# Phase rows in four slots, filter stores in four pieces, and projection weights one channel tile a pack, in a convolution and attention kernel

## The chip, the cores and the metric

The kernel runs on the eight cores of one Trainium2 chip. Each core works on its own two images of a batch of 16 and does not talk to the others. The metric is device microseconds of the slowest core. Below, PE is TensorE, DVE is VectorE, ACT is ScalarE, POOL is GpSimd and SP is SyncE, which here only issues DMAs.

## The reference, cut to what matters

Two layers with a residual around each; x is (16, 512, 64, 64).

```python
def layer0(x):                                # x: group-normalized, b c h w
    key = softmax(einsum('bchw,oc->bohw', x, K_w) + K_b, over the pixels)        # 49 maps
    f = einsum('bcn,bnk->bck', x, key)                                          # one 7x7 filter per image and channel
    f = einsum('bcij,oc->boij', f, conv0_w) + conv0_b
    f = relu((f - mean) * rsqrt(var + eps) * ln_w + ln_b)
    f = einsum('bcij,oc->boij', f, conv1_w) + conv1_b
    return depthwise_conv(x, f, pad 3)        # every channel with its own 7x7 filter
def layer1(x):                                # x: group-normalized, b c n
    A = WA x + bA;  B = softmax(WB x + bB, over m);  V = softmax(WV x + bV, over m)
    return WR ((A B^T) V) + bR
x = x + layer0(group_norm(x));  x = x + layer1(group_norm(x))
```

## The kernel before, in words

Everything is written by hand, engine by engine, with semaphores between them. What stands in a queue is executed in the order of the program; a wait holds everything behind it on that engine.

The 512 channels are four tiles (CT) of 128 partitions. For each of the two images a core first splits the normalized pixels into a high and a low float16 part and stores them, sorted by phase, in DRAM (`normalized`). It computes logits, softmax and the filters, and then comes the stretch that the change touches: the depthwise convolution.

The convolution goes over 32 packs (`for k in range(PACKS)`) of 16 channels; 8 packs make a tile (PPT). For one pack four engines work in a row:

- SP fetches the pack's phase rows, 288 KB, into a slot of XS (`fetch_x`, issued on line 535). There are X_RING = 3 slots, so `fetch_x(k)` waits on `pack_done` until PE is through with pack k - 3. Ahead of the loop it issues the first three.
- SP fetches the filters for two packs at a time with 8 DMAs of 60 KB (`fetch_filters`, line 548) into RAW or TW. It waits on `toep_ready` for the builds of the packs whose slot it takes. A filter is first spread over its record on chip by DVE (`spread_taps`, line 1322; tile 2 behind the build of pack 4, tile 3 behind the build of pack 10), then stored to DRAM by SP (`store_filters`, line 554), and only then fetched. Tile 0 is stored ahead of the loop, tiles 1, 2 and 3 at the head of packs 1, 6 and 15 (FR_STORE_AT), each with one DMA of 1 MB. `store_filters` waits for the taps. `fetch_filters` for the first pack of a tile waits for that tile's store.
- DVE builds the pack's Toeplitz matrices with four copies (`build`, line 1350) into one of two places, alternately in TW and N. It waits for the filters and for PE to be done with the pack two before.
- PE runs 72 matmuls (line 1668) into one of four banks. It waits for the phase rows, for the build, and for ACT to have emptied the bank.
- ACT scales the result into one of two slots of YS (`ys_ready`, line 973) and stores it to DRAM (`convolved`, line 977). It may not write into a slot until the store of two packs before has landed.

The result goes back into the image: after packs 6 and 9 for tile 0, 14 and 17 for tile 1, 22 and 25 for tile 2 (`Y_FIRST`, `Y_SECOND`) ACT issues four DMAs each that bring `convolved` back into YN (`fetch_y`, line 963). DVE and POOL then each add two of four column groups to X (lines 1361 and 722); DVE does its part behind the build of packs 13, 21 and 29. Behind the builds of packs 14 and 15, 22 and 23 it measures the sums, and statistics of the tile follow: a root on ACT (line 833) and `scale_out` on DVE (from line 1105) behind the builds of packs 19 and 27. After pack 31 the projections of layer 1 start on PE (line 1694).

The weights of these projections (W1f, 768 KB, and WR, 256 KB) are loaded at the end of SP's pack 17 (lines 588 and 589). DVE splits W1f into two float16 parts behind the builds of packs 19 and 20 (lines 1402 and 1405). The part of N where W1f lands serves until pack 8 as room for the bias (line 1201 and on).

SP's loop over the packs is the place of most of the change. In the kernel before it reads, cut to its order:

```python
for k in range(PACKS):
    if k in FR_STORE_AT: store_filters(...)                 # 1 MB, waits for the taps
    if k % PAIR == 0 and ahead < PACKS: fetch_filters(ahead // PAIR)   # 8 DMAs for packs k+2 and k+3
    if k >= X_RING: fetch_x(k)                              # waits for PE's pack k - X_RING
    if k == 2 * PPT + 1: load W1f; load WR
```

Of the kernel before, what the change touches and what calls it, by code (L numbers as in the profile page):

```python
# [26 lines left out]
F32 = mybir.dt.float32  # L27
# [5 lines left out]
P = 128  # L33
# [4 lines left out]
CT = C // P  # L38
K = 7
KK = K * K  # L40
# [8 lines left out]
PACK = CHUNK // PIX  # L49
PC = GC * PACK  # L50
PACKS = C // PC
PPT = P // PC
# [12 lines left out]
XROW = 2 * XPART  # L65
# [7 lines left out]
K_SCALE = 256.0  # L73
W_SCALE = 32.0
F_SCALE = 8.0
X_RING, R_RING, T_RING, Y_RING, B_RING = 3, 3, 2, 2, 4
OUTS = CT * CHUNKS
O_RING, O_LEAD = 8, 5
XS_SIZE = 4096
LAST_OUT = 2  # L80
RAW_SLOTS = 6
NR = 4
# [9 lines left out]
HIGHS_AT = {2 * PPT + 3 + m: (m,) for m in range(CHUNKS)} | {  # L92
    3 * PPT + 4 + m: (CHUNKS + 2 * m, CHUNKS + 2 * m + 1) for m in range(CHUNKS // 2)}

FR_STORE_AT = (1, 6, 15)
SPREAD_TAPS_AT = {4: 2, 10: 3}
SHARED, LOWS_MEANWHILE, LOWS_EARLY = CHUNKS + 2, 2, 2
assert LOWS_EARLY + 3 * LOWS_MEANWHILE >= CHUNKS and SHARED + 2 * LOWS_MEANWHILE <= (CT - 2) * CHUNKS
# [64 lines left out]
def conv_attention_program(nc, x, KwT, Kb, c0T, c0b, lnw, lnb, c1T, c1b, w1T, b1, WRT, bR, out):  # L163
    with ExitStack() as ctx:
        def sb(name, shape, dt):
            return ctx.enter_context(nc.sbuf_tensor(name, shape, dt))
# [20 lines left out]
        S_AT, S_RING = PHASED, 2  # L187
# [3 lines left out]
        W1f = N[:, (CT - 1) * PHASED:(CT - 1) * PHASED + 2 * CT * QKV].bitcast(F32).rearrange("p (t k) -> p t k", t=CT)  # L191
# [47 lines left out]
              arena[:, tail:tail + 2 * CHUNK].bitcast(F32), arena[:, tail + 2 * CHUNK:tail + 4 * CHUNK].bitcast(F32)]  # L239

        XN1 = [N[:, CT * PHASED - (r + 1) * 2 * CHUNK:CT * PHASED - r * 2 * CHUNK].bitcast(F32) for r in range(NR)]
        xs_used = X_RING * PACK * XROW
        assert xs_used + 2 * CT * KK <= XS_SIZE

        FH, FL = (XS[:, k:k + CT * KK].rearrange("p (t k) -> p t k", t=CT) for k in (xs_used, xs_used + CT * KK))

# [21 lines left out]

        MX4 = F1
        MX, MC, DG = sb("MX", [P, KK], F32), sb("MC", [P, 1], F32), sb("DG", [P, KK], F32)  # L270
        SE, RD = sb("SE", [P, KK], F32), sb("RD", [P, KK], F32)
        SCR = F0[:, :, :].rearrange("p t k -> p (t k)")[:, 0:C // GC]

        SC, RSC = sb("SC", [P, CT], F32), sb("RSC", [P, CT], F32)
# [189 lines left out]
        def _(sp):  # L464
# [29 lines left out]
            def image(i, more):  # L494
# [36 lines left out]
                def fetch_x(k):  # L531

                    if k >= X_RING:
                        sp.wait_ge(pack_done, i * PACKS + k - X_RING + 1)
                    sp.dma_start(bass.AP(XS, k % X_RING * PACK * XROW, [[XS_SIZE, P], [XROW, PACK], [1, XROW]]),
                                 bass.AP(ND, k * PC * NROW, [[XROW, P], [GC * NROW, PACK], [1, XROW]])
                                 ).then_inc(xs_in[k % X_RING], 16)
# [13 lines left out]
                def store_filters(t, c0, c1, signal):  # L551

                    sp.wait_ge(fr_ready, (i * CT + t + 1) * SH)
                    sp.dma_start(bass.AP(FRD, (t * P + c0) * SREC, [[SREC, c1 - c0], [1, SREC]]),
                                 bass.AP(N, c0 * CT * NROW + S_AT + t % S_RING * SREC, [[CT * NROW, c1 - c0], [1, SREC]])
                                 ).then_inc(signal, 16)

                for k in range(X_RING):
                    fetch_x(k)

                store_filters(0, 0, PAIR * PC, fr_first_stored)
# [6 lines left out]
                    for h in range(2):  # L568
                        sp.dma_start(filters_in_slot(0, 1, g, h), filters_stored(0, 1, g)).then_inc(raw_first, 16)
                for k in range(PACKS):  # L570
                    if k in FR_STORE_AT:
                        store_filters(FR_STORE_AT.index(k) + 1, 0, P, fr_stored[FR_STORE_AT.index(k) + 1])
                    ahead = k + PAIR
                    if k == 0:
                        fetch_filters(0)
                        sp.wait_ge(fr_stored[0], (i + 1) * 16)
                        apart(sp)
                    if k % PAIR == 0 and ahead < PACKS:
                        if ahead % PPT == 0:

                            sp.wait_ge(fr_stored[ahead // PPT], (i + 1) * 16)
                            apart(sp)
                        fetch_filters(ahead // PAIR)
                    if k >= X_RING:
                        fetch_x(k)

                    if k == 2 * PPT + 1:
                        sp.dma_start(W1f, w1T).then_inc(w1_in, 16)
                        sp.dma_start(WR, WRT).then_inc(w1_in, 16)

                for s in range(Y_RING):
# [231 lines left out]
        def _(act):  # L823
# [98 lines left out]
            def image(i, more):  # L922
# [42 lines left out]
                for k in range(PACKS):  # L965
# [23 lines left out]
                    for m in HIGHS_AT.get(k, ()):  # L989
                        if m == CHUNKS:  # L990

                            for u in range(CT):
                                act.wait_ge(fr_stored[u], (i + 1) * 16)
                                apart(act)
                        high(i, m)
                root(CT - 2, 1)
# [55 lines left out]
        def _(v):  # L1052
# [185 lines left out]
            def image(i, more):  # L1238
# [77 lines left out]
                def spread_taps(t):  # L1316

                    if t >= S_RING:
                        v.wait_ge(fr_stored[t - S_RING], (i + 1) * 16)
                    for c in range(SH):  # L1320
                        at = S_AT + t % S_RING * SREC + c * COPY
                        v.tensor_copy(
                            bass.AP(N, at, [[CT * NROW, P], [SH * COPY + 2 * SROW, HALF], [2 * SROW, K], [SROW, 2], [1, SROW]]),
                            bass.AP(FR, t * 2 * FROW + SH - 1 - c, [[FRW, P], [0, HALF], [SROW, K], [FROW, 2], [1, SROW]])
                        ).then_inc(fr_ready, 1)
# [48 lines left out]
                for k in range(PACKS):  # L1374
# [23 lines left out]
                        scale_out(tile_at(k, VAR_AT + 1), 1)  # L1398

                    if k == 2 * PPT + 3:  # L1400
                        v.wait_ge(w1_in, (i + 1) * 32)
                        ch.step(v.tensor_scalar(W1h, W1f, W_SCALE, None, ALU.mult))
                    if k == 2 * PPT + 4:
                        v.wait_ge(dve, ch.n)
# [107 lines left out]
        def _(pe):  # L1512
# [63 lines left out]
            def image(i, more):  # L1576
# [134 lines left out]


                pe.wait_ge(w1_split, i + 1)
                pe.wait_ge(w1_in, (i + 1) * 32)
                pe.wait_ge(ys_ready, (i + 1) * PACKS * PACK)

                early_phases = (PREFILL - 1) // SH + 1
# [120 lines left out]
```

## Time and profile before

| what | value |
|---|---|
| three runs | 857.14, 863.55, 867.86 us (median 863.55) |
| the profiled execution | 858.92 us, of which its slowest core's span is 857.2 us |
| spans of the eight cores in it | 839.0 to 857.2 us |
| PE busy in the span | 638.6 us (75%) |
| DVE, ACT, POOL busy | 598.9, 386.1, 256.9 us |
| mean granted TensorE clock of the slowest core | 0.850 of full speed |

The profile is of core 1, the slowest. A span runs from a core's first to its last instruction; what lies between it and the time of the execution is start and end. The convolution's packs run on PE from 143.9 us to about 329 us for the first image and from 547.4 us to about 727 us for the second.

### The profile page before, as it was taken

How to read it: one execution, taken by the hardware profiler on the slowest of the kernel's cores; microseconds unless marked ns; L12 is line 12 of the kernel's file. 1: busy time of each engine (PE TensorE's matmuls, PEld its weight loads, DVE VectorE, ACT ScalarE, POOL GpSimd, SP SyncE). 2: the span in 40 equal slices, each digit the busy share in tenths (PEclk: the TensorE clock that was granted, in tenths of full speed). 3: DMA queues.
4: the chain of work that ended last, by engine and by line, in shares of the span. 5: the costliest groups of instructions: out<-in, count | busy, mean ns of one | idle time of the engine just before them, and what ended most of it. 6: DMA issues, size and time to landing. Idle time of an engine off the chain costs nothing.

```text
span 857.2 us, 19374 instructions; the slowest of 8 cores (839.0 to 857.2 us)
## 1 busy us (share of the span) xinstructions
PE 638.6 (75%) x7812; PEld 528.4 (62%) x7812; DVE 598.9 (70%) x1063; ACT 386.1 (45%) x885; POOL 256.9 (30%) x220
## 2 busy tenths in 40 slices
PE   0224763988477988799898696499696796969988
PEld 0224653988477875466543595499696796537643
DVE  5776564653949887889777756445775969887457
ACT  1877730211113465585698642022213345658520
POOL 3655070000404223642377305000402221654210
PEclk9956985989688998979987667588888899969999
DMA  8825144879696865949069993689969594100027
GB/s 277 299 112 229 44 141 141 225 165 210 161 269 149 203 164 182 334 159 333 1 216 300 326 312 119 171 231 218 275 142 251 127 231 112 53 0 2 1 98 295
DMA packets 133626, 155.95 MB, mean 182 GB/s; under 512 B 42912, under 2 KB 108960, under 8 KB 127904
## 3 DMA queue, kind: packets, MB, share of 16 engines
q1 hardware_dynamic: 90752, 122.47, 47.1%
q10 hardware_dynamic: 42784, 32.24, 15.3%
q8 instruction: 62, 1.02, 0.5%
q14 instruction: 28, 0.23, 0.1%
HBM read 83.37 MB, written 71.30 MB: 180 GB/s over the span
## 4 chain that ended last, share of the span: by engine, by line
PE 34%; DVE 26%; DMA 17%; ACT 11%; issue 6%; ACTq 4%; POOL 2%; SPq 2%; DVEq 0%; POOLq 0%
PE bank L1668 13%; PE bank L1694 9%; DVE X L1361 5%; DMA YN<-convolved 4%; DVE TW L1350 4%; DMA convolved<-YS 4%; ACT N L868 4%; PE bank L1767 3%; DMA XS<-normalized 3%; PE bank L1591 3%; DVE N L1134 3%; ACTq L963 3%; DVE ST L1177 3%; DVE N L1350 2%; PE bank L1611 2%
## 5 line engine op out<-in xcount | busy, mean ns | idle before, releaser
L1668 PE MATMUL bank<-XS,TW 128*128 128x120 f16 (+1 forms) x2304 | 157.7, 238 | 70.3 <-DVE TW L1350 47.9
L1668 PEld LDWEIGHTS bank<-XS,TW 128*128 128x128 f16 x2304 | 153.2, 108 | 72.9 <-issue 50.5
L973 ACT ACTIVATE YS<-bank,SCM 128x128 f32<-128x128 f32 x256 | 72.9, 366 | 236.8 <-PE bank L1668 157.0
L1694 PE MATMUL bank<-N 128*128 128x384 f16 x768 | 151.7, 348 | 7.9 <-ACT XS L1002 5.0
L1668 PE MATMUL bank<-XS,N 128*128 128x120 f16 (+1 forms) x2304 | 142.7, 226 | 13.8 <-DVE N L1350 12.7
L1668 PEld LDWEIGHTS bank<-XS,N 128*128 128x128 f16 x2304 | 138.8, 102 | 14.7 <-issue 14.7
L1694 PEld LDWEIGHTS bank<-N 128*128 128x128 f16 x768 | 79.2, 104 | 59.9 <-issue 15.6
L722 POOL TENSOR_TENSOR X<-X,YN 128x1024 f32<-128x1024 f32 x8 | 30.2, 3804 | 238.4 <-DMA YN<-convolved 238.4
L1350 DVE COPY TW<-RAW 32x1536 f16<-32x1536 f16 x88 | 57.3, 651 | 53.7 <-PE bank L1668 38.1
L837 ACT ACTIVATE N<-X,NRM 128x512 f32<-128x512 f32 (+1 forms) x96 | 73.1, 804 | 30.1 <-DMA convolved<-YS 7.4
L1177 DVE BATCH_NORM_STATS2 ST<-X 128x6 f32<-128x512 f32 x128 | 80.2, 679 | 3.7 <-DMA X<-x 2.8
L1350 DVE COPY N<-RAW 32x1536 f16<-32x1536 f16 x88 | 63.1, 717 | 23.3 <-PE bank L1668 19.7
L1767 PE MATMUL bank<-YN,XS 128*128 128x512 f32 x128 | 64.7, 652 | 8.0 <-DVE XS L1487 3.7
L1031 ACT ACTIVATE TW<-TW,NM 128x128 f32<-128x128 f32 x128 | 50.0, 391 | 33.6 <-DVE NM L1455 33.4
L729 POOL TENSOR_SCALAR TW<-TW,RR 128x128 f32<-128x128 f32 x64 | 38.5, 602 | 76.5 <-DVE RR L1438 76.5
L1361 DVE TENSOR_TENSOR X<-X,YN 128x1024 f32<-128x1024 f32 x24 | 54.0, 2314 | 8.1 <-DMA YN<-convolved 8.0
L1767 PEld LDWEIGHTS bank<-YN,XS 128*128 128x128 f32 x128 | 24.4, 202 | 41.8 <-issue 21.5
L713 POOL TENSOR_TENSOR N<-N 128x512 f16<-128x512 f32 x20 | 27.6, 1382 | 71.7 <-ACT N L837 71.7
L1591 PE MATMUL bank<-IDh,N 128*128 128x128 f16 x512 | 45.1, 242 | 1.2 <-DVE TW L1152 1.2
L691 POOL TENSOR_SCALAR N<-X,NRM 128x512 f32<-128x512 f32 x16 | 30.9, 1940 | 49.0 <-DVEq L1118 39.7
L877 ACT ACTIVATE XS<-bank 128x1024 f16<-128x1024 f16 x32 | 32.4, 1023 | 28.2 <-PE bank L1591 28.2
L1171 DVE COPY XS<-bank 128x1024 f16<-128x1024 f16 x32 | 21.9, 691 | 25.6 <-PE bank L1591 24.9
(159 smaller groups left out, 1016.6 us busy)
## 6 DMA issues: line engine op xcount, KB each, us to landing
XS<-normalized SPq DMA_DIRECT2D x64, 288.0 KB, 5.1
X<-x SPq DMA_DIRECT2D x16, 1024.0 KB, 15.6
convolved<-YS ACTq DMA_DIRECT2D x64, 256.0 KB, 5.2
YN<-convolved ACTq DMA_DIRECT2D x56, 256.0 KB
RAW<-filters SPq DMA_DIRECT2D x160, 60.0 KB, 4.1
normalized<-N SPq DMA_DIRECT2D x4, 2304.0 KB, 8.7
normalized<-N SPq DMA_DIRECT2D x8, 1152.0 KB, 16.4
layer<-X SPq DMA_DIRECT2D x4, 2048.0 KB, 14.0
```

The lines of the kernel that those rows point to most:

```text
L729: pool.tensor_scalar(AE[:, s, 2 * MID:], AE[:, s, 2 * MID:], RR[:, s, 1:2], None, ALU.mult).then_inc(v_scaled, 1)
L837: return act.activation(o, x, ACT.Identity, scale=NRM[:, 0, t:t + 1], bias=NRM[:, 1, t:t + 1])
L868: act.activation(phased(0, t, ph, 0), by_column(XN[k % NR]), ACT.Copy).then_inc(hi0_ready, 1)
L973: act.activation(YS[:, s, at], bank[k % B_RING][:, at], ACT.Copy, scale=SCM[:, n:n + 1]).then_inc(ys_ready, 1)
L1031: act.activation(AE[:, s, at], TB[:, s, at], ACT.Exp, bias=NM[:, s, m:m + 1], accum_out=SS[:, s, m:m + 1]).then_inc(exp_done, 1)
L1177: v.bn_stats(ST[:, t, k, :], X[:, t, k * CHUNK:(k + 1) * CHUNK]).then_inc(stats, 1)
L1350: v.tensor_copy(bass.AP(into, g * PHASES * tp + t_at + g * SH, [[tp, PHASES], [TOEP, PACK], [ROWS * GC * SH, 2 * FB], [GC * SH, ROWS], [1, ...
L1361: v.tensor_tensor(xv, xv, yv, ALU.add).then_inc(x1_added, 1)
L1591: mm = pe.transpose(half[T_BANK[nt % NR]][:, a:a + P], pixels(0, t, nt, lo), IDh[:, :])
L1668: mm = pe.matmul(o, lhs, rhs, start=(n == 0 and wl == 0 and xl == 0), stop=(n == len(blocks) - 1 and wl == 1))
L1694: mm = pe.matmul(o, pixels(1, t, nt, lo), wt[:, t, :], start=(fresh and t == tiles[0] and lo == 0 and wt is W1h), stop=(last and t == tile ...
L1767: pe.matmul(bank[O_BANK[k % 4]][:, :], GT[:, t * P:(t + 1) * P], V[:, j * CHUNK:(j + 1) * CHUNK], start=True, stop=True).then_inc(o_done, 1)
```

## The change

The phase rows get a fourth slot. XS grows from 4096 to 4608 elements a partition; the small filter parts FH and FL, which stood behind the third slot, now lie in the fourth, so the first fetch into it waits until PE has read them (`f_pe`). Still three fetches are issued ahead of the loop and `fetch_x(k)` still stands in pack k, but its wait is now for pack k - 4. RD, a small tile of the softmax, shares the room of DG.

The stores of the filter tiles 1, 2 and 3 become four DMAs of 32 partitions (256 KB) each, at packs 1 to 4, 5 to 8 and 15 to 18, and they stand behind the pack's `fetch_filters` and `fetch_x` in place of ahead of them. W1f is loaded with one DMA of 192 KB for each channel tile at packs 12 to 15, and WR at pack 16. The counts that others wait for follow.

```diff
-X_RING, R_RING, T_RING, Y_RING, B_RING = 3, 3, 2, 2, 4
+X_RING, R_RING, T_RING, Y_RING, B_RING = 4, 3, 2, 2, 4
-XS_SIZE = 4096
+XS_SIZE = 4608
-FR_STORE_AT = (1, 6, 15)
+FR_STORE_AT, PARTS = (1, 5, 15), 4
+W1_AT = PPT + 4
-        xs_used = X_RING * PACK * XROW
-        assert xs_used + 2 * CT * KK <= XS_SIZE
+        xs_used = (X_RING - 1) * PACK * XROW
+        assert X_RING * PACK * XROW <= XS_SIZE and 2 * CT * KK <= PACK * XROW
-        SE, RD = sb("SE", [P, KK], F32), sb("RD", [P, KK], F32)
+        SE, RD = sb("SE", [P, KK], F32), DG
@@ fetch_x
                     if k >= X_RING:
                         sp.wait_ge(pack_done, i * PACKS + k - X_RING + 1)
+                    elif k == X_RING - 1:
+                        sp.wait_ge(f_pe, (i + 1) * 2)
@@ SP, ahead of the loop
-                for k in range(X_RING):
+                for k in range(X_RING - 1):
                     fetch_x(k)
@@ SP, the loop
-                    if k in FR_STORE_AT:
-                        store_filters(FR_STORE_AT.index(k) + 1, 0, P, fr_stored[FR_STORE_AT.index(k) + 1])
                     ahead = k + PAIR
...
-                            sp.wait_ge(fr_stored[ahead // PPT], (i + 1) * 16)
+                            sp.wait_ge(fr_stored[ahead // PPT], (i + 1) * PARTS * 16)
                             apart(sp)
                         fetch_filters(ahead // PAIR)
-                    if k >= X_RING:
+                    if k >= X_RING - 1:
                         fetch_x(k)
-
-                    if k == 2 * PPT + 1:
-                        sp.dma_start(W1f, w1T).then_inc(w1_in, 16)
+                    for t, first in enumerate(FR_STORE_AT):
+                        if 0 <= k - first < PARTS:
+                            store_filters(t + 1, (k - first) * P // PARTS, (k - first + 1) * P // PARTS, fr_stored[t + 1])
+
+                    if 0 <= k - W1_AT < CT:
+                        sp.dma_start(W1f[:, k - W1_AT, :], w1T[:, k - W1_AT, :]).then_inc(w1_in, 16)
+                    if k == W1_AT + CT:
                         sp.dma_start(WR, WRT).then_inc(w1_in, 16)
@@ ACT, DVE and PE: the waits on fr_stored (PARTS * 16 for tiles 1 to 3) and on w1_in
-                        v.wait_ge(w1_in, (i + 1) * 32)
+                        v.wait_ge(w1_in, (i + 1) * (CT + 1) * 16)
```

## Rows read from the trace of the kernel before

**Rows 1.** Waits of core 1 over the span: us in total, times, longest us.
```profile
PE bank L1668 <- DVE TW L1350: 47.9, 10, 11.2
...
PE bank L1668 <- DMA XS<-normalized: 21.5, 5, 6.5
```

**Rows 2.** Timeline of PE, first image: start, us, what, [idle before, releaser].
```profile
162.62 4.20 PE L1668 MATMUL bank<-XS,TW 128*128 128x128 f16 x72
166.66 4.20 PE L1668 MATMUL bank<-XS,N 128*128 128x128 f16 x72
175.03 6.59 PE L1668 MATMUL bank<-XS,TW 128*128 128x128 f16 x72 [4.17 <-DMA XS<-normalized]
...
197.68 5.56 PE L1668 MATMUL bank<-XS,TW 128*128 128x128 f16 x72 [3.95 <-DMA XS<-normalized]
...
226.59 6.40 PE L1668 MATMUL bank<-XS,TW 128*128 128x128 f16 x72 [11.23 <-DVE TW L1350]
...
250.82 6.26 PE L1668 MATMUL bank<-XS,TW 128*128 128x128 f16 x72 [5.09 <-DMA XS<-normalized]
```

**Rows 3.** Timeline of PE, second image.
```profile
598.30 4.21 PE L1668 MATMUL bank<-XS,TW 128*128 128x128 f16 x72 [1.72 <-DMA XS<-normalized]
...
647.69 5.82 PE L1668 MATMUL bank<-XS,TW 128*128 128x128 f16 x72 [6.52 <-DMA XS<-normalized]
```

**Rows 4.** Timeline of SP's queue, first image (issue times).
```profile
153.17 3.86 SPq L548 DMA_DIRECT2D RAW<-filters  x8
...
162.34 0.34 SPq L554 DMA_DIRECT2D filters<-N  x1
162.80 6.37 SPq L548 DMA_DIRECT2D RAW<-filters  x8
169.21 1.01 SPq L535 DMA_DIRECT2D XS<-normalized  x2
...
233.44 0.50 SPq L588 DMA_DIRECT2D N<-w1T  x1
...
234.47 6.29 SPq L548 DMA_DIRECT2D RAW<-filters  x8
240.81 1.43 SPq L535 DMA_DIRECT2D XS<-normalized  x2
```

**Rows 5.** DMA issues of the page: count, KB each, median us to landing.
```profile
XS<-normalized SPq DMA_DIRECT2D x64, 288.0 KB, 5.1
...
filters<-N SPq DMA_DIRECT2D x6, 1024.0 KB, 6.7
...
filters<-N SPq DMA_DIRECT2D x2, 256.0 KB, 3.1
```

**Rows 6.** Timeline of ACT, first image.
```profile
190.23 0.37 ACTq L977 DMA_DIRECT2D convolved<-YS  x1
...
201.06 1.14 ACT L973 ACTIVATE YS<-bank,SCM 128x128 f32<-128x128 f32 x4 [9.21 <-DMA convolved<-YS]
...
202.80 4.28 ACTq L963 DMA_DIRECT2D YN<-convolved  x4
...
249.83 1.14 ACT L973 ACTIVATE YS<-bank,SCM 128x128 f32<-128x128 f32 x4 [5.94 <-DMA convolved<-YS]
```

**Rows 7.** Timeline of DVE, first image.
```profile
215.24 6.46 DVE L1361 TENSOR_TENSOR X<-X,YN 128x1024 f32<-128x1024 f32 x2 [5.61 <-DMA YN<-convolved]
...
228.87 2.29 DVE L1350 COPY N<-RAW 32x1536 f16<-32x1536 f16 x4
...
254.30 0.17 DVE L1105 RECIPROCAL NS<-NS 128x1 f32<-128x1 f32 x1 [6.23 <-ACT NS L833]
```

**Rows 8.** Stretches: us, busy us of PE, PEld, DVE, ACT, POOL, PEclk, DMA share, GB/s.
```profile
202.00:216.00 14.00, 13.36 (x239) 13.18 (x235) 5.19 (x9) 2.49 (x9) 0.61 (x1) 1.00 0.94 204
...
227.00:246.00 19.00, 18.72 (x292) 18.55 (x290) 14.41 (x30) 3.43 (x12) 0.00 (x0) 0.89 0.60 152
```

**Rows 9.** Timeline of ACT, second image: the eviction of pack 17.
```profile
646.90 1.14 ACT L973 ACTIVATE YS<-bank,SCM 128x128 f32<-128x128 f32 x4 [4.90 <-DMA convolved<-YS]
```

More of the change, by code:

```diff
@@ L992, in image @@
                             for u in range(CT):
-                                act.wait_ge(fr_stored[u], (i + 1) * 16)
+                                act.wait_ge(fr_stored[u], (i + 1) * (PARTS if u else 1) * 16)
                                 apart(act)
@@ L1318, in spread_taps @@
                     if t >= S_RING:
-                        v.wait_ge(fr_stored[t - S_RING], (i + 1) * 16)
+                        v.wait_ge(fr_stored[t - S_RING], (i + 1) * (PARTS if t > S_RING else 1) * 16)
                     for c in range(SH):
@@ L1713, in image @@
                 pe.wait_ge(w1_split, i + 1)
-                pe.wait_ge(w1_in, (i + 1) * 32)
+                pe.wait_ge(w1_in, (i + 1) * (CT + 1) * 16)
                 pe.wait_ge(ys_ready, (i + 1) * PACKS * PACK)
```

## The prediction

> **What bounds the kernel now.** I read the page first: PE is busy for 75% of the span, no engine for more (the small table above). The list of waits says what PE's convolution stands still for: 47.9 us for builds by DVE that write TW and 21.5 us, in five waits, for the phase rows XS [rows 1]. A measurement of this kernel can tell about 2% (17 us) from no change, so a change that went for the 21.5 us alone could just be seen if all came back. Whether it does depends on what stands behind each wait, so I went to the timelines.
>
> PE's timeline shows the beat: a pack starts 4.04 us after the one before (162.62 and 166.66), and the five waits for XS are short holes in it: 4.17 us before pack 6, 3.95 before pack 10 and 5.09 before pack 18 of the first image [rows 2], 1.72 before pack 10 and 6.52 before pack 18 of the second [rows 3]. The first pack after a long hole takes 6.59, 5.56, 6.26 or 5.82 us in place of 4.20; the one after the hole of 1.72 us takes 4.21. So a hole of 4 us and more costs another 1.4 to 2.4 us for the lower granted clock behind it (mean 1.00 in the unbroken stretch from 202 to 216, 0.89 from 227 to 246, whose first pack is a slow one [rows 8]). All eight cores wait before pack 18 of both images.
>
> The builds are late for another reason. Pack 14 starts after 11.23 us of waiting for DVE [rows 2], and DVE had waited for YN, the convolution's output on its way back, which landed at 215.2 and was then added for 6.46 us [rows 7]. Behind that lies a chain on ACT: the output of pack 7 is stored at 190.2 and lands at 201.06, only then can ACT empty pack 9's bank, then it issues the four loads of YN (202.8 to 207.1), and they land 8 us later [rows 6, 7]. PE was done with pack 9 at 197.68 - 3.95 = 193.7 [rows 2]. This chain runs through DMA transfers that take 8 to 11 us while the DMA engines are 94% busy [rows 8]. I call it the output chain. A tile's end is given by it, not by PE's pace.
>
> **The change part by part.**
>
> *A. Pack 6.* SP stores tile 2's taps at 162.34, as soon as DVE has spread them, issues 8 filter DMAs until 169.17 and only then fetch 6, which lands at about 175.0; PE wanted it at 175.03 - 4.17 = 170.9 [rows 2, 4]. The change leaves this order: the first piece of the store stands at the end of pack 5, waits for the same taps, and the filters and fetch 6 stand behind it. So the fourth slot doesn't move fetch 6 ahead. What changes is the size of what lies in front, 256 KB in place of 1 MB. With a quiet queue the same 8 issues took 3.86 us [rows 4]. Bounds: as now, 6.37 us and a landing of 5.8 (hole 4.2), or 3.86 and the 3.1 us that a transfer of 256 KB takes [rows 5]: 162.8 + 3.9 + 3.1 = 169.8, no hole. I take 162.8 + 4.4 + 4.3 = 171.5, a hole of 0.8 us, nearer to the quiet row because three quarters of the store are gone. That gives back 4.17 - 0.8 = 3.4 us, and 6.59 - 4.20 = 2.4 us of the slow pack: 5.8 us. In the second image there is no such hole, so nothing there. Whatever pack 6 gains, pack 7's store and with it the output chain gain too. Range of the term: 0 to 6.6 us.
>
> *Pack 10.* Both holes (3.95 and 1.72 us) will go, since fetch 10 need no longer wait for pack 7 but for pack 6. I cost them at nothing: pack 9's bank is emptied by the output chain, at 201.06 in the first image, so pack 14 is no earlier. Late next is DVE's pack 14, as now. If that cover were gone, they would be worth 3.95 + 1.36 + 1.72 = 7.0 us.
>
> *B. The weights and tile 3's store in their new place.* W1f at packs 12 to 15, WR at pack 16 and the first piece of the store at pack 15 come out of SP's queue while pack 9's output is stored and YN comes back. There the DMA engines are 94% busy and move 204 GB/s over 14 us [rows 8]. 768 KB at 204 GB/s are 3.8 us of all engines. If the load of YN had to wait for all of it, pack 14 would be 3.8 us later; if ACT's transfers share the engines with SP's and SP's queue is full anyway, nothing. The old 1 MB store of tile 3 began at 211.6, 4 us before YN landed, and becomes smaller there, which could even give back a microsecond. Range -1 to 3.8, I take 1.5 us in each image, in the lower half because only about half of W1f falls before YN's landing. Sum: 3 us lost.
>
> *C. Pack 18.* Now fetch 17 waits for pack 14, then W1f, WR, 8 filter DMAs (6.29 us) stand in front of fetch 18, issued at 240.8; it lands at 250.8 [rows 2, 4]. After the change fetch 17 waits for pack 13 (done before the long hole), the weights are gone, and the filters can be issued when build 15 is done, at 228.87 + 2.29 = 231.2 [rows 7]. 231.2 + 6.3 = 237.5, and with 5.1 us to land [rows 5] 242.6; PE wants it at 245.7. The hole goes, with the slow pack 5.09 + 2.06 = 7.2 us in the first image and 6.52 + 1.61 = 8.1 in the second. But DVE is next. It can't build pack 20 before `scale_out` of tile 0, which starts at 254.30 because it waits for ACT's root, and ACT stands at pack 17's bank until 249.83, waiting for the store of pack 15, 10 us on its way [rows 6, 7]; in the second image until 646.90 [rows 9]. In the first image build 20 then waited under 1 us for pack 18, in the second hardly at all. So with the output chain as it is, the hole is worth 1 us at most. What can give more is that 1 MB leaves the stretch in which those stores are under way: at 152 to 204 GB/s that is 5 to 7 us of transfer, of which one quarter of tile 3's store comes back. PE is done with pack 17 at 245.7, so pack 17's bank can be emptied up to 4 us earlier, and then root, W1f's split, build 20, the load of YN for tile 1 and all behind it come that much earlier. Bounds 0 to 8.1 us an image (the second if DVE too were in time). I take 3: most of the 4 us that ACT can gain. Sum: 6 us.
>
> *The small ones.* Added on SP's queue: 9 store pieces and 3 weight DMAs an image at 0.34 to 0.50 us each, about 5 us of issue over 185 us; they are issued while SP would wait for `pack_done`, so nothing. If that cover were gone, the 5 us would stand ahead of the fetches. The spread of tile 3's taps and the filters of tile 1 wait for the last piece, at pack 4, 2 packs ahead of its use: nothing. RD in DG and the wait for `f_pe` (PE has read the filter parts before it starts on pack 0): nothing. Denser packs may be granted a lower clock; no row shows what it would be, and I leave it in the range.
>
> **The sum.** 5.8 - 3 + 6 = 8.8 us. The profiled execution took 858.92 us (span 857.2), so 850.1 for it. The median of the three runs is 863.55, 0.54% over the profiled one; scaled by that I forecast 854.7 us, say 855.
>
> **The rivals.**
>
> *The fetches were the bound.* All five holes go and the builds follow: 21.5 us and the slow packs, 2.39 + 1.36 + 2.06 + 1.61 = 7.4, together 28.9, of which pack 10's 7.0 stay hidden: about 22, so 842. For it: the hole before pack 18 stands in every core, and shorter landings shorten the output chain too. Against: DVE's and ACT's waits above.
>
> *The output chain decides, and nothing comes back.* The holes move from XS to DVE: 863. For it: 47.9 us of waits for builds against 21.5, and the order of SP at pack 6 is unchanged.
>
> *The weights delay the output chain (the other side).* The place is the stretch up to 216 us, where the engines are 94% busy. In it fall W1f, WR and up to three pieces of tile 3's store, since SP now runs ahead: 1.75 MB, 8.6 us at 204 GB/s, against 1 MB that stood at its end. If the load of YN is pushed back by all of it, pack 14 is 8 us later in each image, 16 in sum, and A gives back 5.8: 869.1 for the profiled execution, 874 scaled. From about 5 us an image on it beats A and C together.
> Here the Trainium skill has a rule against the change: its page "DMA: Bandwidth & Descriptors" (section "Measured (HBM→SBUF, 128 partitions, SWDGE, issued from GpSimd)") says to batch transfers to a megabyte or more. This case's rows agree that pieces cost more (one of 1 MB 6.7 us, one of 256 KB 3.1, so four in a row 12.4), and by that rule alone the three stores would take 17 us longer an image; nobody waits for them that long.
> The same page (section "Queues, rings and completion order") has each DMA engine take turns between the queues packet by packet; by it ACT's loads would keep about half of an engine against any number of SP's DMAs, which speaks for the lower half of B. No row here shows the turns.
>
> *The change doesn't do what it says*: fetch 6 and 18 stay late because the 8 filter issues ahead of them, not the slots, hold them. Then only B is left: 867. I count it with the second rival.
>
> **How the numbers follow.** Forecast 0.50; all holes 0.17; nothing comes back 0.22; the other side 0.11. Faster by over 2% (below 846.3) is the second case's greater part and a tail of the first, 0.16; slower by over 2% (above 880.8) only the far end of the last case, 0.04; within, 0.80. The range: A at 6.6, B at -1 and C near 5 an image give 19 us less, 845; to hold a part of the case of all holes I go to 841. Upward 0 for A and C and 2 us for B an image give 868.
>
> **What would show it.** In the changed profile PE should wait for XS under 5 us in all, and pack 18 should start within 1 us of pack 17's end. The wait before pack 14 should stay at 7 to 12 us, the 47.9 us for TW should hardly fall. ACT should empty pack 17's bank some 3 us sooner after pack 14's start (now 23.2 us in the first image). The forecast is wrong if pack 14 comes over 3 us later after pack 6 than now (51.6 us from start to start), or if the wait for TW falls with that for XS.

## The result, and the profile after

The changed kernel takes 873.42 us (median of 4 runs, 869.26 to 875.12) against 862.09 us before (4 runs): 1.31% more, ratio 1.0131 with an interval of 1.0077 to 1.0185. The forecast was 855, with a range up to 868. The profiled execution took 872.80 us against 858.92; its slowest core is core 5, where it had been core 1.

The waits of PE in the convolution, core 5 of the changed kernel (us in total, times, longest), answer to [rows 1]:

```profile
PE bank L1673 <- DVE TW L1355: 81.7, 11, 12.9
...
PE bank L1673 <- DMA XS<-normalized: 12.7, 8, 3.5
```

The wait for phase rows fell, from 18.2 to 24.9 us in the eight cores before to 11.7 to 16.5 after. The wait for builds in TW nearly doubled, from 29.2 to 47.9 before to 64.6 to 81.7. PE's timeline shows where (start, us, what, idle before), and answers to [rows 2]:

```profile
167.43 6.81 PE L1673 MATMUL bank<-XS,TW 128*128 128x128 f16 x72 [3.36 <-DMA XS<-normalized]
...
198.60 4.21 PE L1673 MATMUL bank<-XS,TW 128*128 128x128 f16 x72 [3.07 <-DMA XS<-normalized]
...
227.04 6.05 PE L1673 MATMUL bank<-XS,TW 128*128 128x128 f16 x72 [12.11 <-DVE TW L1355]
...
258.66 5.63 PE L1673 MATMUL bank<-XS,TW 128*128 128x128 f16 x72 [4.76 <-DVE TW L1355]
...
277.72 6.30 PE L1673 MATMUL bank<-XS,TW 128*128 128x128 f16 x72 [9.40 <-DVE TW L1355]
```

These are packs 4, 10, 14, 20 and 22. The hole before pack 18 is gone (at most 1.1 us in any core), and in this core that before pack 6 too; in six of the other seven it is still there, 0.7 to 3.8 us. The hole before pack 10 stays (2.9 and 3.5 us in the two images, means of the cores, against 2.5 and 2.2 before), and there is a new one before pack 4. PE waits for DVE in new places, packs 20 and 22, and longer before pack 14 (10.2 and 9.4 us against 4.1 and 4.1, means of the cores). What DVE waits for ahead of pack 14 is YN's landing. In core 5 of the changed kernel ACT empties pack 9's bank and issues the load of YN for tile 0:

```profile
198.22 1.14 ACT L978 ACTIVATE YS<-bank,SCM 128x128 f32<-128x128 f32 x4 [5.78 <-DMA convolved<-YS]
199.40 0.37 ACTq L982 DMA_DIRECT2D convolved<-YS  x1
199.97 3.01 ACTq L968 DMA_DIRECT2D YN<-convolved  x4
```

and POOL and DVE start on it when it has landed (POOL's timeline, same core):

```profile
215.81 8.92 POOL L727 TENSOR_TENSOR X<-X,YN 128x1024 f32<-128x1024 f32 x2 [85.42 <-DMA YN<-convolved]
```

From the issue at 199.97 to the add at 215.81 are 15.8 us. The same core of the kernel before, ACT and then POOL:

```profile
195.39 2.44 ACTq L963 DMA_DIRECT2D YN<-convolved  x4
```

```profile
206.00 8.93 POOL L722 TENSOR_TENSOR X<-X,YN 128x1024 f32<-128x1024 f32 x2 [75.96 <-DMA YN<-convolved]
```

10.6 us there. The table has means of all eight cores for the stretches from pack to pack, from start to start:

| mean of 8 cores, us | before, image 1 / 2 | changed, image 1 / 2 | difference |
|---|---|---|---|
| pack 0 to 6 | 30.7 / 29.5 | 31.3 / 29.4 | +0.6 / -0.1 |
| pack 6 to 14 | 45.0 / 43.4 | 48.7 / 48.1 | +3.7 / +4.7 |
| of it, load of YN for tile 0 (issue to add) | 10.1 / 10.4 | 14.1 / 14.1 | +4.0 / +3.7 |
| pack 14 to 22 | 49.8 / 49.5 | 50.0 / 50.2 | +0.2 / +0.7 |
| of it, load of YN for tile 1 | 10.0 / 9.6 | 12.8 / 12.1 | +2.8 / +2.5 |
| pack 22 to 31 | 47.0 / 48.0 | 50.0 / 49.0 | +3.0 / +1.0 |

The convolution grew by some 14 us over both images, and the kernel by 11. Most of what pack 14 lost is in one transfer, a load of 1 MB that takes 4 us longer.

How full the DMA engines are while that load is under way, core 5 of the kernel before and then of the changed one (us, busy us of PE, PEld, DVE, ACT, POOL, clock, DMA share, GB/s), answers to [rows 8]:

```profile
195.39:206.20 10.81, 10.50 (x188) 10.32 (x184) 4.78 (x9) 2.29 (x8) 0.20 (x1) 1.00 1.08 234
```

```profile
199.97:215.81 15.84, 14.97 (x267) 14.79 (x264) 4.57 (x9) 2.28 (x8) 0.00 (x0) 1.00 1.03 230
```

The rate is about the same in both, and the engines have work all the time; the longer stretch just holds more bytes: 2.5 MB against 3.6 MB. The same two stretches by DMA queue (packets, MB, time of the packets as a share of the 16 engines' span; q10 is ACT's queue, q1 SP's), before and then changed:

```profile
q10 hardware_dynamic: 1709, 1.61, 68.7%
q1 hardware_dynamic: 1758, 0.89, 37.9%
```

```profile
q1 hardware_dynamic: 3086, 1.84, 54.5%
q10 hardware_dynamic: 2048, 1.78, 47.5%
```

So SP's bytes doubled and ACT's hardly changed. SP's queue of the changed kernel in that stretch, in short:

```profile
199.73 0.58 SPq L592 DMA_DIRECT2D N<-w1T  x1
200.43 7.67 SPq L551 DMA_DIRECT2D TW<-filters  x8
208.14 0.58 SPq L538 DMA_DIRECT2D XS<-normalized  x1
208.77 1.45 SPq L592 DMA_DIRECT2D N<-w1T  x1
210.27 0.48 SPq L538 DMA_DIRECT2D XS<-normalized  x1
210.79 0.91 SPq L557 DMA_DIRECT2D filters<-N  x1
211.74 2.14 SPq L592 DMA_DIRECT2D N<-w1T  x1
213.92 5.64 SPq L551 DMA_DIRECT2D RAW<-filters  x8
```

All parts of the change are in it: fetches that run ahead, quarters of the weights, a piece of the store. Which of them makes the load late can't be read from here. Three theories were open. W: the weights and pieces in that stretch fill the engines (the rival on the other side in the prediction). S: with four slots SP's fetches no longer stop when PE stops, and run beside the load. P: the pieces cost by themselves.

### The profile page after: what moved, and what is told of

Its sections match the earlier page's. It is cut to its first block, busy times and chain, and to the rows that moved or that the text cites. A ratio compares the mean times of both kernels' runs of the same rounds, so it can differ in the third digit from the quotient of the medians.

```text
span 871.1 us, 19398 instructions; the slowest of 8 cores (859.6 to 871.1 us)
## 1 busy us (share of the span) xinstructions
PE 623.5 (72%) x7812; PEld 516.8 (59%) x7812; DVE 600.8 (69%) x1063; ACT 384.9 (44%) x885; POOL 266.4 (31%) x220
## 4 chain that ended last, share of the span: by engine, by line
PE 28%; DMA 24%; DVE 23%; ACT 10%; issue 5%; ACTq 5%; SPq 3%; POOL 1%; DVEq 0%; POOLq 0%
PE bank L1673 10%; PE bank L1699 9%; DMA convolved<-YS 6%; DVE X L1366 6%; DMA YN<-convolved 6%; DVE TW L1355 4%; ACTq L968 4%; PE bank L1772 3%; DMA YN<-conv_weights 3%; DMA out<-XS 3%; ACT N L873 3%; ACT YS L978 2%; DVE N L1139 2%; DVE N L1355 2%; DMA out<-RAW 2%
## 5 line engine op out<-in xcount | busy, mean ns | idle before, releaser
L1673 PE MATMUL bank<-XS,TW 128*128 128x120 f16 (+1 forms) x2304 | 156.7, 237 | 94.1 <-DVE TW L1355 81.7
L1699 PE MATMUL bank<-N 128*128 128x384 f16 x768 | 146.5, 339 | 2.7 <-ACT XS L1007 2.7
L1673 PE MATMUL bank<-XS,N 128*128 128x120 f16 (+1 forms) x2304 | 138.0, 222 | 7.7 <-DVE N L1355 6.9
L1673 PEld LDWEIGHTS bank<-XS,N 128*128 128x128 f16 x2304 | 133.9, 99 | 8.5 <-issue 8.1
L727 POOL TENSOR_TENSOR X<-X,YN 128x1024 f32<-128x1024 f32 x8 | 36.0, 4524 | 246.7 <-DMA YN<-convolved 246.7
L1772 PE MATMUL bank<-YN,XS 128*128 128x512 f32 x128 | 62.8, 626 | 14.3 <-DVE RAW L1492 8.7
L1366 DVE TENSOR_TENSOR X<-X,YN 128x1024 f32<-128x1024 f32 x24 | 60.8, 2601 | 16.8 <-DMA YN<-convolved 16.6
L1355 DVE COPY N<-RAW 32x1536 f16<-32x1536 f16 x88 | 52.2, 593 | 19.6 <-PE bank L1673 15.8
L718 POOL TENSOR_TENSOR N<-N 128x512 f16<-128x512 f32 x20 | 32.9, 1658 | 73.0 <-ACT N L842 73.0
L1596 PE MATMUL bank<-IDh,N 128*128 128x128 f16 x512 | 42.6, 233 | 1.2 <-DVE TW L1157 1.2
L1355 DVE COPY TW<-TW 32x1536 f16<-32x1536 f16 x40 | 34.1, 852 | 9.9 <-PE bank L1673 8.1
```

The costliest lines, as they stand in the source:

```text
L727: pool.tensor_tensor(xv, xv, yv, ALU.add).then_inc(x1_added, 1)
L1355: v.tensor_copy(bass.AP(into, g * PHASES * tp + t_at + g * SH, [[tp, PHASES], [TOEP, PACK], [ROWS * GC * SH, 2 * FB], [GC * SH, ROWS], [1, ...
L1366: v.tensor_tensor(xv, xv, yv, ALU.add).then_inc(x1_added, 1)
L1596: mm = pe.transpose(half[T_BANK[nt % NR]][:, a:a + P], pixels(0, t, nt, lo), IDh[:, :])
L1673: mm = pe.matmul(o, lhs, rhs, start=(n == 0 and wl == 0 and xl == 0), stop=(n == len(blocks) - 1 and wl == 1))
L1699: mm = pe.matmul(o, pixels(1, t, nt, lo), wt[:, t, :], start=(fresh and t == tiles[0] and lo == 0 and wt is W1h), stop=(last and t == tile ...
```

## The experiments

All ratios are against the kernel before, on the same chip; the runs named with e, f, g and h were each taken on a chip of their own. "Hold" is a wait in SP's queue, explained at f1_slots_hold. "Load" is that of YN for tile 0, mean of the eight cores, first / second image; a dash stands where no value is given.

| kernel | slots | hold | stores in pieces | weights | ratio (95%) | load, us | pack 6 to 14, us |
|---|---|---|---|---|---|---|---|
| changed | 4 | no | yes | packs 12 to 16 | 1.0131 (1.0077 to 1.0185) | 14.1 / 14.1 | 48.7 / 48.1 |
| e1_slots | 4 | no | no | pack 17 | 1.0086 (1.0052 to 1.0120) | 13.2 / 12.8 | 47.0 / 46.2 |
| e2_stores | 3 | no | yes | pack 17 | 1.0048 (1.0007 to 1.0089) | 10.4 / 10.2 | 45.5 / 44.5 |
| e3_weights | 3 | no | no | packs 12 to 16 | 0.9978 (0.9928 to 1.0027) | 10.9 / 10.4 | 45.1 / 43.4 |
| e4_no_weights | 4 | no | yes | pack 17 | 1.0105 (1.0035 to 1.0175) | 13.5 / 12.8 | 46.3 / 45.8 |
| f1_slots_hold | 4 | yes | no | pack 17 | 0.9927 (0.9890 to 0.9963) | 9.4 / 9.5 | 44.1 / 43.6 |
| f2_hold | 3 | yes | no | pack 17 | 1.0029 (0.9985 to 1.0073) | 9.3 / 10.1 | 45.0 / 43.1 |
| f3_slots_unused | 4, waits of 3 | no | no | pack 17 | 1.0004 (0.9969 to 1.0038) | 10.4 / 9.8 | 45.9 / 44.0 |
| f4_no_slots | 3 | no | yes | packs 12 to 16 | 1.0020 (0.9981 to 1.0058) | 10.8 / 11.3 | 44.5 / 46.0 |
| g1_changed_hold | 4 | yes | yes | packs 12 to 16 | 1.0043 (1.0001 to 1.0086) | 11.8 / 11.8 | 46.6 / 46.2 |
| g2_hold_weights | 4 | yes | no | packs 14 to 18 | 0.9975 (0.9943 to 1.0006) | 9.6 / 9.6 | 44.5 / 42.9 |
| g3_hold_tile0 | 4 | pack 14 | no | pack 17 | 1.0023 (0.9992 to 1.0053) | 9.3 / 9.3 | 44.1 / 42.4 |
| g4_extra_copy | 3 | no | no | pack 17 | 1.0033 (1.0005 to 1.0061) | 10.8 / 11.4 | 46.2 / 43.6 |
| h1_hold_stores | 4 | yes | yes | pack 17 | 1.0008 (0.9959 to 1.0057) | 10.9 / 10.6 | 45.6 / 45.8 |
| h2_hold_early_weights | 4 | yes | no | packs 12 to 16 | 0.9968 (0.9929 to 1.0007) | 10.2 / 9.7 | 44.7 / 42.8 |
| h3_slots_hold_again | 4 | yes | no | pack 17 | 0.9962 (0.9920 to 1.0004) | - | - |

### One part at a time

**e1_slots**: the slots alone, on the kernel before.

```diff
-X_RING, R_RING, T_RING, Y_RING, B_RING = 3, 3, 2, 2, 4
+X_RING, R_RING, T_RING, Y_RING, B_RING = 4, 3, 2, 2, 4
```

with XS_SIZE, the place of FH and FL, RD, and the wait for `f_pe` as in the change.

> Only the fourth slot for the phase rows, on the kernel before; stores and weights stay. In the changed kernel the second load of YN for tile 0 takes 14.1 us from its issue to the add on POOL, against 10.1 to 10.4 before, and 12.5 for tile 1 against 9.8 (means over the cores). Theory W (the weights and the pieces in that stretch fill the DMA engines): here the load stays near 10 us, the hole before pack 6 stays, and the time is 0 to 6 us under that of before. Theory S (with four slots SP's fetches no longer stop when PE stops, and run beside the load of YN): the load takes 12 us or more, and the time is 4 us or more over that of before.

Measured: 0.86% slower, and the load takes 13.2 and 12.8 us. This is what theory S expects. Core 5 again (POOL): the load was issued at 198.84 and the add starts at

```profile
214.50 8.88 POOL L724 TENSOR_TENSOR X<-X,YN 128x1024 f32<-128x1024 f32 x2 [87.41 <-DMA YN<-convolved]
```

15.7 us, as in the changed kernel, with no weights and no pieces beside it.

**e2_stores**: the stores of tiles 1 to 3 in four pieces behind the fetches, nothing else.

```diff
-FR_STORE_AT = (1, 6, 15)
+FR_STORE_AT, PARTS = (1, 5, 15), 4
```

with SP's loop and the waits on `fr_stored` as in the change.

> Only the stores of tiles 1 to 3 in four pieces behind the fetches; three slots, weights at pack 17. Theory W: tile 3's pieces fall behind the landing of YN mostly, so within 3 us of before. Theory S: no change, as SP still stops with PE. Theory P (pieces by themselves cost: each is another DMA in front of the next filters): the load of YN 12 us or more and 3 to 8 us slower.

Measured: 0.48% slower, with an interval that just leaves out no change; the load stays at 10.4 and 10.2 us. That is 4 us, within the 3 to 8 of theory P, whose longer load is not there, and more than the nothing of theory S. So the pieces cost something, but not through this load.

**e3_weights**: the weights alone.

```diff
-                    if k == 2 * PPT + 1:
-                        sp.dma_start(W1f, w1T).then_inc(w1_in, 16)
+                    if 0 <= k - W1_AT < CT:
+                        sp.dma_start(W1f[:, k - W1_AT, :], w1T[:, k - W1_AT, :]).then_inc(w1_in, 16)
+                    if k == W1_AT + CT:
                         sp.dma_start(WR, WRT).then_inc(w1_in, 16)
```

> Only the weights, one channel tile a pack from the twelfth on. With three slots SP comes to packs 12 to 15 later than in the changed kernel, so the pieces fall from pack 12 of PE to the landing of YN. Theory W: the load of YN for tile 0 takes 12 to 14 us, pack 14 comes 2 to 4 us later, and what pack 18 gains (hole smaller by 3 us) makes up half: 0 to 5 us slower. Theory S: the load stays near 10 us, and the time is 0 to 5 us under that of before.

Measured: no change (0.9978), and the load 10.9 and 10.4 us. Theory W falls for three slots: 2 to 3 quarters of the weights (in one core all 4) are issued from 8 us before the load to its landing, and it takes at most 0.8 us longer.

**e4_no_weights**: the changed kernel with the weights at pack 17 in whole (the diff of e3, turned round).

> The changed kernel with the weights back at pack 17 in whole. Theory W: the load of YN for tile 0 back at 11 us or less, 8 us faster than the changed kernel, so at most 4 us over before. Theory S: 13 us or more, as slow as the changed kernel (10 us or more over before).

Measured: 1.0105, load 13.5 and 12.8 us. Taking the weights out of the changed kernel gives back some 0.3%, which is inside the intervals.

### Is it the slot, or what it lets through?

**f1_slots_hold**: four slots, and at the head of packs 14, 22 and 30 SP waits until YN of the tile before has landed. This wait is the hold.

```diff
                 for k in range(PACKS):
...
+                    if k % PPT == PPT - 2 and k > PPT:
+                        sp.wait_ge(y_in, y_landed(i, k // PPT - 1))
+                        apart(sp)
                     ahead = k + PAIR
```

> Four slots on the kernel before, and SP waits at the head of packs 14, 22 and 30 until YN of the tile before has landed; its filters and phase rows for the packs from there on come behind that. Theory S: what lengthens the load of YN is what SP issues beside it. Then the load for tile 0 takes 8 to 10.5 us (13.0 with four slots alone), that for tile 1 10 to 11, pack 14 comes 42 to 44 us after pack 6 (46.6), and the time is at least 6 us under that of the four slots alone, about that of before or up to 8 us faster. Rival L (the fourth slot costs through its place or through its wait for PE's reading of the filter parts, not through what is in flight): it stays 6 us or more over before.

Measured: 0.9927, so 1.6% under the four slots alone, and the load takes 9.4 and 9.5 us. SP's queue in core 5 of this kernel stands still from 193.4 to the landing:

```profile
186.02 6.17 SPq L550 DMA_DIRECT2D RAW<-filters  x8
192.24 1.14 SPq L537 DMA_DIRECT2D XS<-normalized  x2
207.62 5.03 SPq L550 DMA_DIRECT2D TW<-filters  x8
212.69 0.44 SPq L537 DMA_DIRECT2D XS<-normalized  x1
```

and the load, issued at 199.33, is there when POOL starts:

```profile
207.63 8.96 POOL L727 TENSOR_TENSOR X<-X,YN 128x1024 f32<-128x1024 f32 x2 [76.28 <-DMA YN<-convolved]
```

8.3 us in place of 15.7. While the load is under way SP's queue moves 0.10 and 0.17 MB here (means of the cores) and 1.49 and 1.54 MB in e1. That is the case for theory S: the same slots, the same bytes over the whole kernel, another order.

**f2_hold**: the same three lines with three slots.

> The same hold on the kernel before, with its three slots. Theory S: little is issued beside the load that could be held, so the load for tile 0 shrinks by 0.5 to 2 us, and the time is between 5 us faster and 3 us slower. Rival L: the same; the run is the partner of the one with four slots, and the difference between the two is what the slots are worth when the load of YN is left alone: theory S says the four slots are then faster by 0 to 8 us, rival L slower by 6 or more.

Measured: 1.0029, no change. With three slots the hold gives little: SP moves only 0.76 and 0.78 MB beside the load to begin with, and 0.50 and 0.62 with the hold. With four slots it is worth 1.6%. With the hold in place the fourth slot is worth 1.0% (0.9927 against 1.0029), or 0.7% by the second measurement of f1 (h3 below).

**f3_slots_unused**: four slots laid out, the wait of three kept.

```diff
-                        sp.wait_ge(pack_done, i * PACKS + k - X_RING + 1)
+                        sp.wait_ge(pack_done, i * PACKS + k - X_RING + 2)
```

on e1_slots. Only fetch 3, the first into the fourth slot, goes without that wait.

> Four slots are laid out, with the new place of the filter parts and of RD, but a fetch still waits for the pack three before, as in the kernel before. Theory S: the time of before within 2 us, the load of YN 10 to 10.5 us. Rival L: 6 us or more over before.

Measured: 1.0004. The layout and RD in DG cost nothing that can be measured; rival L is out.

**f4_no_slots**: the changed kernel with three slots.

> The changed kernel with three slots: stores in four pieces and the weights by channel tile stay. Theory S: the sum of the two single runs, 0.5% minus 0.2%, so 0 to 5 us over before, and 6 us or more under the changed kernel; the load of YN 10.5 to 11.5 us. Against theory S, if the pieces and the weights cost what the changed kernel lost: 9 us or more over before.

Measured: 1.0020, the sum of e2 and e3 within its interval. Of the 1.31% of the change, 1.1 goes when the one slot goes.

### Does the hold repair the change, and what is left?

**g1_changed_hold**: f1's three lines in the changed kernel.

> The changed kernel as it is, with SP's hold at the head of packs 14, 22 and 30 added. Theory S: the hold repairs the change: the load of YN for tile 0 falls from 14.1 to 9.5 to 11.5 us (two quarters of the weights are still beside it) and pack 14 comes 45 us or less after pack 6; 8 us or more under the changed kernel, so from 0 to 8 us faster than before. Rival P (pieces and weights are what makes it slow, the slots only add): the hold takes at most 4 us back and the kernel stays over 6 us behind before.

Measured: 1.0043. The hold gives back 0.9% (7.6 us), more than the 4 us that rival P allows, and less than the 8 us and more of theory S, which also expected to come out level with the kernel before. The load is still 11.8 us in both images, over the 9.5 to 11.5 that was expected, and SP's queue still moves 0.83 and 1.08 MB beside it. Something of the change is left that the hold doesn't reach.

**g2_hold_weights**: four slots and hold, stores whole, weights at packs 14 to 17 and WR at 18.

```diff
-W1_AT = PPT + 4
+W1_AT = 2 * PPT - 2
```

> Four slots and the hold, stores as before, and the weights by channel tile at packs 14 to 17 with WR at pack 18, so behind the hold. Theory S: nothing of it is beside the load of YN for tile 0, and pack 18's fetch loses the 1 MB ahead of it: 0 to 3 us faster than slots and hold alone (which were 0.73% under before). Rival P: 3 us or more slower than slots and hold alone.

Measured: 0.9975. It is 0.5% over f1's first measurement and 0.1% over the second (h3 below), all within the intervals. The weights by channel tile bring nothing that can be measured.

**g3_hold_tile0**: the hold at pack 14 alone.

```diff
-                    if k % PPT == PPT - 2 and k > PPT:
+                    if k == 2 * PPT - 2:
```

> Four slots with the hold at pack 14 alone. Theory S: each load of YN pays for its own neighbours. The load for tile 0 falls to 9.5 us as with three holds, that for tile 1 stays at 12 to 13 us and packs 22 to 31 stay at 49 to 51 us; about a third to a half of what the three holds gave (13 us), so within 4 us of before, above or below. Rival L: no effect of the hold, 6 us or more over before.

Measured: 1.0023, between the slots alone and all three holds. The load for tile 0 is 9.3 us, that for tile 1, not held, 12.9 and 12.5 us, and packs 22 to 31 take 51.0 and 48.9 us. Each load pays for its own neighbours.

**g4_extra_copy**: the kernel before and a copy of 768 KB from DRAM to DRAM in SP's queue, for which nobody waits until the end. It leaves nothing out and adds nothing to the output.

```diff
+                    if k == PPT + 5:
+                        sp.dma_start(SPARE.ap().rearrange("p (t k) -> p t k", t=CT), w1T).then_inc(spare_in, 16)
```

> The kernel before with one copy more, for which nobody waits: 768 KB from DRAM to DRAM, issued by SP behind the fetch of pack 13, so beside the load of YN for tile 0. It does nothing for the output. Theory S: at the 224 GB/s that moved in this stretch 768 KB are 3.5 us, so the load takes 12.5 to 14.5 us in place of 10.2, pack 14 comes 2 to 5 us later in each image, and the time is 4 to 9 us over before. If the load only waits for the slots of something else: under 1 us an image and no change.

Measured: 1.0033, 2.8 us, and the load 0.7 and 1.0 us longer: under a third of what I expected. The bytes did come: while the load was under way SP's queue moved 1.25 and 1.36 MB with the copy, 0.76 and 0.78 without. But ACT's queue moved less, 1.33 and 1.41 MB against 1.48 in the kernel before and 1.55 and 1.52 in e1, where SP's share is the same. At the 118 to 120 GB/s of ACT's queue in e1, the 0.22 and 0.11 MB that it has less are 1.9 and 0.9 us of the 2.4 and 1.4 us between the two loads; that is an estimate. So the length of the load follows ACT's own bytes too, and the price per byte of SP's that I had assumed is wrong. Why fewer of ACT's bytes fall beside the load with the copy was not tested.

**h1_hold_stores** and **h2_hold_early_weights**: slots and hold with one other part each, as in the change.

> Four slots, the hold, and the stores in four pieces behind the fetches; weights at pack 17 in whole. The changed kernel with the hold came out 1.1% behind slots and hold alone; either the pieces of the stores or the place of the weights carry that. If it is the pieces (which took 0.5% with three slots): 5 to 10 us over slots and hold alone, though the load of YN for tile 0 stays at 9.5 to 10 us, since the pieces of tile 3 come behind the hold. If it is the place of the weights: within 3 us of slots and hold alone.

> Four slots, the hold, stores as before, and the weights at packs 12 to 15 with WR at 16: two quarters are issued ahead of the hold. If the place of the weights carries the 1.1%: the load of YN for tile 0 takes 11.5 to 13.5 us and the kernel is 5 to 10 us over slots and hold alone. If it is the pieces of the stores: the load at most 10.5 us and within 3 us of it.

Measured: 1.0008 and 0.9968. The pieces come out 0.5% to 0.8% behind slots and hold (0.9962, 0.9927), near the 0.48% that they cost alone, though the intervals overlap; the weights in their early place cost nothing that can be measured. Packs 6 to 14 agree: 45.6 and 45.8 us with the pieces, 44.7 and 42.8 with the weights. The load is 10.9 and 10.6 us with the pieces, over the 9.5 to 10 that was expected, and 10.2 and 9.7 with the weights. PE's timelines show one place where the pieces undo the slot: with four slots and whole stores (e1, f1, g2, g3, h2) the hole before pack 10 is 0.0 to 0.6 us (means of the cores), with four slots and pieces (changed, e4, g1, h1) it is 2.6 to 3.7 us.

**h3_slots_hold_again**: f1 once more.

> Slots and hold alone once more, beside the two above and in more rounds, for the version that beat both kernels by its first measurement (0.9927 of before, 0.9890 to 0.9963). If that holds: 0.989 to 0.997. If it was luck of the draw: 0.998 or more.

Measured: 0.9962 (0.9920 to 1.0004), in the range set for "it holds", with an interval that just reaches no change. Both measurements together say about half a per cent faster than the kernel before, and 1.7% to 2.0% faster than the changed one.

## Why the prediction was wrong

The sum was 5.8 - 3 + 6 = 8.8 us faster; it came out 11 us slower.

*The step that failed is C's account of what leaves and what comes into the stretch of the YN loads.* I credited the 1 MB of weights that leaves, and asked of the fourth slot only when fetch 18 would land. I did not ask what SP would issue in the time in which it had stood still. With three slots its wait for PE's pack was also the pause in which ACT's load got through. The runs show it: slots alone 0.86% slower with a load of 13 us; slots with SP held, 0.73% and 0.38% faster in two measurements, with a load of 9.4 us. Pack 18's hole did go, in all cores, as I had said; others of 4 and 8 us (means of the cores) came before packs 20 and 22. But the load for tile 1 took 2.8 and 2.5 us longer, ACT emptied pack 17's bank only 1.0 and 0.4 us sooner after pack 14 (I had said 3), and packs 14 to 22 took 0.2 and 0.7 us more instead of 3 less.

*B* gave pack 14 1.5 us later per image and put that down to the weights and tile 3's store. It was 3.7 and 4.7 us, more than half of it from the slot: in e1 2.0 and 2.8 us of it are there with neither weights nor pieces. Packs 22 to 31, where tile 2's load meets the same traffic (+3.0 and +1.0 us), had no term at all.

*A* gave 5.8 us for pack 6. The order of SP's queue at pack 6 is as I read it. In the profiled core and one other the hole there is gone, in the other six 0.7 to 3.8 us of it are left, and another has come before pack 4: pack 4 starts 20.5 us after pack 0 in the first image, 18.8 before, and packs 0 to 6 gained nothing. In the kernels with the pieces it is 19.9 to 20.8 us in the first image, in those without 18.8 to 19.6. I took the smaller store as a gain for what is behind it. The page of the changed kernel, DMA issues, answers to [rows 5]:

```profile
filters<-N SPq DMA_DIRECT2D x26, 256.0 KB, 5.1
```

A piece of 256 KB takes 5.1 us here, only a quarter less than the 6.7 of a whole megabyte; the 3.1 us that I used was of the one store issued while the queues are quiet. The rule of the Trainium skill ("DMA: Bandwidth & Descriptors", section "Measured (HBM→SBUF, 128 partitions, SWDGE, issued from GpSimd)") to batch to a megabyte spoke against the pieces, and with e2 at +0.48% and h1 the runs side with it. I had set it aside because nobody waits for the stores. Who pays for the pieces was settled in part: pack 4 in the first image is 1.5 us of some 4, and pack 10's hole is another place.

*Pack 10.* I said that both of its holes would go, and put them at nothing. With the slot alone they go; in the changed kernel they stay, for the pieces bring them back (h1). What in the pieces does it is not shown.

*The rivals.* The time fell where the rival on the other side put it (874), and pack 14 comes later after pack 6, as it said. The number is luck: its terms were 8 us an image for pack 14, measured 3.7 and 4.7, less 5.8 for pack 6, which gave nothing. (Its 1.75 MB, 1792 KB, are 1.84 million bytes, so 9.0 us at 204 GB/s and not 8.6.) Its cause fell in the main: it let SP run ahead, but named the weights and the pieces as what does harm, and f4, which has both with three slots, is at +0.20%. It had the right place and the wrong neighbour. "The output chain decides" was right about who decides and wrong in that nothing else would change. "All holes go" is what f1 comes nearest to, and it gives 0.4% to 0.7%, not 2.5%: with the fetches in time, DVE's builds behind the add are next (11 to 12 us from the landing to pack 14, in every kernel).

*What I said would show it.* Waits for XS under 5 us: 12.7. Pack 18 within 1 us of pack 17's end: so in all cores but one. The wait before pack 14 within 7 to 12: 12.1 and 12.9. The wait for TW hardly changed: it nearly doubled.

*The core I read.* All rows ahead of the prediction are core 1's, and for pack 14 it was not like the others. In the first image its pack 14 starts 51.6 us after pack 6, after a wait of 11.23 us; in the other seven cores of that execution it is 40.7 to 46.2 us, after waits of 0.3 to 5.5 us. Five of them also have a hole before pack 6 in the second image (2.0 to 4.6 us), where I saw none. "Over 3 us later than 51.6" was therefore a poor sign of being wrong: the profiled core of the changed kernel takes 48.9 us, and only the means, 45.0 to 48.7 and 43.4 to 48.1, show the loss.

*Why the load loses to SP.* The traces count the bytes of each queue. From the issue of the load for tile 0 to the add, means of the eight cores, first / second image:

| kernel | load, us | SP's queue, MB | ACT's queue, MB | ACT's share | ACT's queue, GB/s |
|---|---|---|---|---|---|
| f1_slots_hold | 9.4 / 9.5 | 0.10 / 0.17 | 1.75 / 1.78 | 95% / 92% | 188 / 188 |
| before | 10.1 / 10.4 | 0.76 / 0.78 | 1.48 / 1.48 | 66% / 66% | 146 / 143 |
| g4_extra_copy | 10.8 / 11.4 | 1.25 / 1.36 | 1.33 / 1.41 | 52% / 51% | 124 / 124 |
| e1_slots | 13.2 / 12.8 | 1.49 / 1.54 | 1.55 / 1.52 | 52% / 51% | 118 / 120 |
| changed | 14.1 / 14.1 | 1.61 / 1.77 | 1.59 / 1.58 | 50% / 48% | 113 / 113 |

The more SP's queue moves, the slower ACT's goes, and the load with it. The Trainium skill ("DMA: Bandwidth & Descriptors", section "Queues, rings and completion order") says that each DMA engine takes turns between the queues that have work; by that, ACT falls to half when SP's queue never runs dry. The shares of 48% to 52% agree with it. I had cited the rule for the harmless half of B; read with the question whether SP's queue runs dry, it would have spoken against the slot.

## What to carry to other kernels

A deeper prefetch ring removes a wait, and a wait is also a pause for everybody else. Where the DMA engines are full, ask which transfer on the critical path gets through in the pause, and put the ring and an explicit hold of the prefetching queue in together: here the slot alone cost 0.9%, the hold alone nothing, both gave half a per cent. Before splitting a transfer, look at what a piece takes in the busy stretch, not in the quiet one. And before pricing a wait from one core's rows, look whether the other cores show it.

## What was not expected of the hardware

The DMA rate in the busy stretch hardly depends on how much is queued: 222 to 224 GB/s while the load is under way before, 229 to 240 after (means of the cores). With SP held it is 202 to 209 GB/s and the load still is the fastest. A copy of 768 KB more in SP's own queue lengthened the load on ACT's queue by 0.7 and 1.0 us, against 3.5 us by its bytes at that rate.
